# Sums over the state-query products of one sequence moved from VectorE to TensorE, products halved by heads, engine orders rewritten

## The edit

`SUM_ON_PE` names the second sequence (r = 1) of both blocks. For it the outer products and the state-query products are laid out key channel first, and `sum_heads` adds the eight key channels as eight 128x128 products with the identity that accumulate in PSUM; in block 1 the product of `inter` comes first in the same accumulation, in place of a ninth term. The first sequence is still summed on VectorE. `apply` and `reduce` now each handle half of the heads (for r = 1, `apply` half of the key channels), with a semaphore count for each half, so that `prefix` of block 1 waits for its half of the state bank alone. All four engine lists are written anew: among other things `x_shift.0` and `x_eps.0` stand ahead of the rotation of the keys, `route.0` ahead of `gate.0.0`, and `sum_heads.1.1` between `project_out.0.1` and `turn_xm.0.0`. The lists are cut here.

```diff
@@ -38,8 +38,9 @@
 KV = HH * DH * DH
 OUTER_ON_DVE = ((0, 0, 1),)
 KEYS, QUERIES = 0, 1
-SUM_ON_PE = ()
+SUM_ON_PE = ((0, 1), (1, 1))
 ROOT_ON_ACT = (("y", 0), ("ln2", 0), ("y2", B - 1))
+BY_DVE = tuple(r for r in range(R) if (1, r) not in SUM_ON_PE)
 TABLE_ON_DVE = ((0, 0), (0, 1))
 SMALL = (("affine", 2), ("count", E), ("bias", E), ("turn", B * 2 * DH), ("decay", B * 2 * H))
 HIGH_ON_DVE = (True, False)
@@ -75,54 +76,55 @@
     pe="""
-        warm.2 warm.2 warm.2 warm.2 centre_wk centre_wv project.0.0 centre_wq project_v.0 project.0.1 project_v.1
-        project.1.0 sum_kv prefix.0.0.0 project.1.1 prefix.0.0.1 warm.0 warm.0 warm.0 prefix.0.1.0 centre_wo
-        prefix.0.1.1 turn_q prefix.1.0.0 inter prefix.1.0.1 prefix.1.1.0 turn_ret.0.0 prefix.1.1.1 project_out.0.0
-        turn_ret.0.1 project_out.0.1 warm.1 warm.1 warm.1 warm.1 warm.1 warm.1 warm.1 warm.1 warm.1 warm.1 turn_xm.0.0
-        turn_xm.0.1 warm.1 warm.1 warm.1 warm.1 gate.0.0 route.0 turn_ret.1.0 turn_ret.1.1 gate.0.1 up.0.0 gate.0.2
-        up.0.1 project_out.1.0 project_out.1.1 gate.0.3 up.0.2 up.0.3 gate.0.4 turn_comb.0 up.0.4 gate.0.5 up.0.5
...
+        warm.2 warm.2 warm.2 warm.2 centre_wk centre_wv project.0.0 centre_wq project_v.0 project.0.1 warm.0
+        project_v.1 project.1.0 sum_kv prefix.0.0.0 project.1.1 prefix.0.0.1 centre_wo warm.0 warm.0 prefix.0.1.0
+        turn_q prefix.0.1.1 inter prefix.1.0.0 sum_heads.0.1 prefix.1.0.1 turn_ret.0.0 prefix.1.1.0 project_out.0.0
+        turn_ret.0.1 prefix.1.1.1 project_out.0.1 warm.1 warm.1 warm.1 sum_heads.1.1 turn_xm.0.0 warm.1 turn_xm.0.1
+        warm.1 warm.1 warm.1 warm.1 route.0 turn_ret.1.0 turn_ret.1.1 gate.0.0 up.0.0 gate.0.1 up.0.1 project_out.1.0
...
     dve="""
-        make_sel table_dve.0.0 x_stats.0 wv_head_sums x_aggr.0 centre_wv_heads x_spread.0 table_dve.0.1 rotate.0.0
-        x_recip.0 rotate_sum.0.0 x_stats.1 x_shift.0 rotate.0.1 x_aggr.1 rotate_sum.0.1 x_shift.1 x_eps.0
-        outer_dve.0.0.1 mask_kv x_recip.1 rotate.1.1 x_eps.1 apply.0.0 rotate_sum.1.1 reduce.0.0 apply.0.1
-        head_var.0.0 reduce.0.1 head_recip.0.0 scale_heads.0.0 head_var.0.1 apply.1.0 head_recip.0.1 scale_heads.0.1
-        reduce.1.0 y_recip.0.0 apply.1.1 y_recip.0.1 first_residual.0.0 first_residual.0.1 reduce.1.1 ln2_recip.0.0
-        ln2_recip.0.1 norm_x1.0.0 norm_x1.0.1 head_var.1.0 head_var.1.1 xm_high_dve.0.0 xm_high_dve.0.1 xm_low.0.0
...
+        make_sel table_dve.0.0 x_stats.0 wv_head_sums x_aggr.0 centre_wv_heads x_shift.0 x_spread.0 rotate.0.0
+        x_recip.0 x_eps.0 rotate_sum.0.0 table_dve.0.1 x_stats.1 rotate.0.1 x_aggr.1 rotate_sum.0.1 outer_dve.0.0.1
+        mask_kv x_eps.1 x_shift.1 rotate.1.1 x_recip.1 apply.0.0.0 rotate_sum.1.1 apply.0.0.1 reduce.0.0.0 apply.0.1.0
+        apply.0.1.1 reduce.0.0.1 apply.1.0.0 head_var.0.0 reduce.1.0.0 head_recip.0.0 scale_heads.0.0 head_var.0.1
+        apply.1.0.1 head_recip.0.1 scale_heads.0.1 reduce.1.0.1 apply.1.1.0 y_recip.0.0 apply.1.1.1 first_residual.0.0
+        y_recip.0.1 first_residual.0.1 ln2_recip.0.0 head_var.1.0 norm_x1.0.0 ln2_recip.0.1 norm_x1.0.1 head_recip.1.0
+        xm_high_dve.0.0 head_var.1.1 xm_high_dve.0.1 xm_low.0.0 xm_low.0.1 scale_heads.1.0 head_recip.1.1
+        scale_heads.1.1 logits.0 best.0 score_gap.0 best_index.0 one_hot.0 hidden.0.0 hidden.0.1 hidden.0.2
...
@@ -260,7 +262,7 @@
 
         PER = dict(
             x_st=1, x_mv=1, x_var=1, x_recip=1, eps_done=1, shift_done=1, k_ps=1, q_ps=1, v_ps=1, v_sb=R,
-            pre_ps=R * HALVES, qs_done=R, q_ab=1, q_done=1,
+            pre_ps=R * HALVES, qs_done=R * HALVES, q_ab=1, q_done=1,
             sq_done=R, gnv_done=R, root_done=R, gnr_done=R, retn_done=R, rett_ps=R, rett_sb=R,
             wo_ps=R, y_var=R, x1_done=R, ln2_var=R, xm_done=R, xmt_ps=R,
             xmlo_done=R, lg_ps=1, lg_sb=1, top_done=1, idx_done=1, gap_done=1, th_done=1, prob_done=1,
@@ -326,15 +328,23 @@
 
             return (sems["q_done"], b + 1) if n == QUERIES else (sems[f"k{b}_done"], 1)
 
-        def summed(b, r):
+        def summed(b, r, h=HALVES - 1):
 
             here = (b, r) in SUM_ON_PE
             same = [(c, q) for c in range(B) for q in range(R) if ((c, q) in SUM_ON_PE) == here]
-            return sems["ret_pe" if here else "ret_dve"], same.index((b, r)) + 1
+            if here:
+                return sems["ret_pe"], same.index((b, r)) + 1
+            return sems["ret_dve"], same.index((b, r)) * HALVES + h + 1
 
         def result(b, r):
 
-            return (bank_v[:, 2 * P:3 * P], bank_k[:, 0:P])[r] if b == 0 else ret_sb[:, r, :]
+            if b == 0:
+                return (bank_v[:, 2 * P:3 * P], bank_k[:, 0:P])[r]
+            return state[r][:, 4 * P:5 * P] if (b, r) in SUM_ON_PE else ret_sb[:, r, :]
+
+        def applied(b, r, h):
+
+            return sems["qs_done"], (b * R + r) * HALVES + h + 1
 
         def tile(t):
             return slice(t * P, t * P + P)
@@ -464,7 +474,7 @@
                 if b == 0:
                     pe.wait_ge(sems["const_upto"], 1)
                 else:
-                    pe.wait_ge(sems["qs_done"], r + 1)
+                    pe.wait_ge(*applied(0, r, h))
                 pe.wait_ge(*outers(b, r, h))
                 mm(state[r][:, half(h)], upto_now[:, :], kv[b][r][h][:, :], start=True, stop=True
                    ).then_inc(sems["pre_ps"], 1)
@@ -480,12 +490,18 @@
 
             def sum_heads(b, r):
 
-                pe.wait_ge(sems["qs_done"], upto("qs_done", b, r + 1))
+                pe.wait_ge(*applied(b, r, HALVES - 1))
                 pe.wait_ge(sems["const_ident"], 1)
-                pe.wait_ge(sems["v_sb"], R if r == 0 else 2 * R)
-                pe.wait_ge(*((sems["kvs_done"], 1) if r == 0 else (sems["k_sb"], 1)))
+                pe.wait_ge(sems["kvs_done"], 1)
+                if b == 0:
+                    if r == 1:
+                        pe.wait_ge(sems["v_sb"], 2 * R)
+                        pe.wait_ge(sems["k_sb"], 1)
+                else:
+                    pe.wait_ge(sems["qt_sb"], 1)
+                    mm(result(b, r), q_t[:, r, :], kv_sum[:, r, :], start=True, stop=False)
                 for u in range(DH):
-                    m = mm(result(b, r), ident[:, :], qs[:, r, tile(u)], start=(u == 0), stop=(u == DH - 1))
+                    m = mm(result(b, r), ident[:, :], qs[:, r, tile(u)], start=(b == 0 and u == 0), stop=(u == DH - 1))
                 m.then_inc(summed(b, r)[0], 1)
 
             def turn_q():
@@ -499,7 +515,7 @@
 
                 pe.wait_ge(sems["qt_sb"], 1)
                 pe.wait_ge(sems["kvs_done"], 1)
-                for r in range(R):
+                for r in BY_DVE:
                     m = mm(bank_q[:, tile(R + r)], q_t[:, r, :], kv_sum[:, r, :], start=True, stop=True)
                 m.then_inc(sems["inter_ps"], 1)
 
@@ -576,7 +592,7 @@
                 if b == 0 and n in PIECE_STARTS:
                     pe.wait_ge(sems["up_lo"], PIECE_STARTS.index(n) + 1)
                 if m == 0:
-                    pe.wait_ge(sems["qs_done"], R + 1)
+                    pe.wait_ge(*applied(1, 0, 1))
                 if m >= 2:
                     pe.wait_ge(*up_used((m - 2) // UNITS, (m - 2) % UNITS))
                 split_product(bank_up[m % 2][:, 0:N], w_up[0], w_up[1], tile(n), b).then_inc(sems["up_ps"], 1)
@@ -587,7 +603,7 @@
                     pe.wait_ge(sems["ct_sb"], upto("ct_sb", b))
                 if b == 0 and j == 0:
                     pe.wait_ge(sems["sel_done"], 1)
-                    pe.wait_ge(sems["qs_done"], 2 * R)
+                    pe.wait_ge(*applied(1, 1, 0))
                 else:
                     pe.wait_ge(sems["cbc_done"], upto("cbc_done", b, j))
                 mm(bank_c[:, 0:N], sel[:, tile(j)], comb_t[b][:, :], start=True, stop=True).then_inc(sems["c_ps"], 1)
@@ -598,7 +614,7 @@
                     pe.wait_ge(sems["ld_downs"], 16)
                     pe.wait_ge(sems["ct_sb"], upto("ct_sb", b))
                     if b == 0:
-                        pe.wait_ge(sems["qs_done"], 2 * R)
+                        pe.wait_ge(sems["retn_done"], upto("retn_done", 1))
 
                 alone = bank_out[b][0] is not bank_out[b][1]
                 mm(bank_out[b][r][:, tile(r)], hid[n][:, tile(r)], w_down[:, tile(n)],
@@ -669,10 +685,11 @@
             def take_inter():
 
                 act.wait_ge(sems["inter_ps"], 1)
-                for r in range(R):
+                for r in BY_DVE:
                     act.wait_ge(*summed(0, r))
-                activate(qs[:, :, :].rearrange("p r (n u) -> p r n u", u=DH + 1)[:, :, :, DH],
-                         bank_q[:, R * P:].rearrange("p (r n) -> p r n", r=R), Copy).then_inc(sems["inter_sb"], 1)
+                for r in BY_DVE:
+                    i = activate(qs[:, r, :].rearrange("p (n u) -> p n u", u=DH + 1)[:, :, DH], bank_q[:, tile(R + r)], Copy)
+                i.then_inc(sems["inter_sb"], 1)
 
             def head_square(b, r):
```

(79 more changed lines are left out.)

## The computation

```python
# retention layer, on layernorm(x)
Q, K, V = (einsum('bsd,hud->bshu', x, W) for W in (WQ, WK, WV))
Q, K = xpos_rotate(Q), xpos_rotate(K)
QK = einsum('bihd,bjhd->bhij', Q, K)
D = decay_mask(s, 1.0 - 2.0 ** (-5.0 - arange(h)))     # causal
R = einsum('bhij,bjhd->bihd', QK * D[None], V)
y = group_norm(R, gamma, beta, h) @ WO
x = x + layernorm(y)
# expert layer, on layernorm(x)
scores, idx = top_k(flat @ router_w.T + router_bias, 2)
combine = zeros.at[rows, idx].add(softmax(scores))
hidden = silu(gate_all) * up_all                       # per expert
out = einsum('nk,nkd->nd', combine, down_all) + shared_expert(flat)
x = x + layernorm(out)
```

## Where the time went without the edit

| | |
|---|---|
| median of 3 runs | 59.41 us (59.27 to 60.33) |
| the profiled execution | 59.39 us; span 57.4 us on its slowest core (56.6 to 57.4 us over the cores) |
| busy: PE, DVE, ACT, POOL | 49.6, 39.2, 33.3, 37.6 us |
| `apply`, L877, 128x1024, x4 | 4.8 us, mean 1209 ns |
| `prefix`, L469, 128x512, 16 records for 8 products | 8.1 us |
| granted clock | 9 tenths or more in all slices |

### Its profile

One profiled execution on the slowest core, in us unless ns is written; L12 is line 12 of the kernel. 1 busy time (PEld: TensorE's weight loads), 2 busy tenths in 40 slices (PEclk: granted clock), 3 DMA queues, 4 the chain that ended last, 5 costly groups with the idle time before them and its releaser, 6 DMA issues. The chain is left out here.

```text
span 57.4 us, 1163 instructions; the slowest of 8 cores (56.6 to 57.4 us)
## 1 busy us (share of the span) xinstructions
PE 49.6 (86%) x328; PEld 42.2 (73%) x328; DVE 39.2 (68%) x125; ACT 33.3 (58%) x100; POOL 37.6 (66%) x65
## 2 busy tenths in 40 slices
PE   1999999999999939839999998999999999999200
PEld 1877979466462419729999887999899999999100
DVE  0805799999999999999693885192502556575930
ACT  4402964571364984749887984865874756492400
POOL 5999409999999999400029595587968649972000
PEclk9999999999999999999999999999999999999999
DMA  0697999920000000000000000000000000000202
GB/s 0 160 265 200 259 274 273 295 106 0 0 0 0 0 6 0 11 0 6 0 0 0 0 0 6 0 11 0 0 0 0 0 0 0 0 11 0 91 1 91
DMA packets 1158, 2.97 MB, mean 52 GB/s; under 512 B 128, under 2 KB 384, under 8 KB 1152
## 3 DMA queue, kind: packets, MB, share of 16 engines
q1 hardware_dynamic: 1152, 2.89, 17.8%
HBM read 2.63 MB, written 0.26 MB: 50 GB/s over the span
## 5 line engine op out<-in xcount | busy, mean ns | idle before, releaser
L745 ACT ACTIVATE cbc<-state 128x256 f32<-128x256 f32 x16 | 6.1, 383 | 4.8 <-PE state L593 4.6
L770 POOL TENSOR_TENSOR kv<-qk,v 128x512 f32<-128x512 f32 x7 | 7.3, 1066 | 2.2 <-ACT v L642 2.1
L469 PE MATMUL state<-kv,upto_now 128*128 128x512 f32 x16 | 8.1, 598 | 0.1
L986 DVE TENSOR_TENSOR hid<-state,part 128x256 f32<-128x256 f32 x8 | 3.4, 424 | 5.2 <-POOL part L1150 3.3
L1150 POOL TENSOR_TENSOR hid<-part,cbc 128x256 f32<-128x256 f32 x8 | 5.8, 732 | 1.6 <-ACT cbc L745 1.4
L1150 POOL TENSOR_TENSOR part<-sil,cbc 128x256 f32<-128x256 f32 x8 | 5.8, 735 | 1.5 <-ACT cbc L745 1.5
L604 PE MATMUL state<-w_down,hid 128*128 128x128 f32 x36 | 6.2, 279 | 0.0
L536 PE MATMUL state<-xm_hi,w_up 128*128 128x256 f32 x18 | 5.8, 323 | 0.0
L418 PE MATMUL state<-zeros 128*128 128x256 f32 (+1 forms) x14 | 4.6, 491 | 1.2 <-POOL zeros L1024 1.2
L593 PE MATMUL state<-comb_t,sel 128*128 128x256 f32 x16 | 5.4, 335 | 0.0
L604 PEld LDWEIGHTS state<-w_down,hid 128*128 128x128 f32 x36 | 5.1, 190 | 0.1
(11 more groups left out here) (192 smaller groups left out, 154.3 us busy)
## 6 DMA issues: line engine op xcount, KB each, us to landing
g_in<-in_gates SPq DMA_DIRECT2D x1, 584.0 KB, 8.2
u_in<-in_ups SPq DMA_DIRECT2D x1, 576.0 KB, 9.0
w_down<-in_downs SPq DMA_DIRECT2D x1, 576.0 KB, 10.1
third<-in_third SPq DMA_DIRECT2D x1, 320.0 KB, 5.8
second<-in_second SPq DMA_DIRECT2D x1, 257.0 KB, 3.7
first<-in_first SPq DMA_DIRECT2D x1, 256.0 KB, 2.7
result<-x SPq DMA_DIRECT2D x2, 128.0 KB, 1.9
```

The lines of the kernel that those rows point to most:

```text
L469: mm(state[r][:, half(h)], upto_now[:, :], kv[b][r][h][:, :], start=True, stop=True).then_inc(sems["pre_ps"], 1)
L745: activate(cbc[j][:, :], bank_c[:, 0:N], Copy).then_inc(sems["cbc_done"], 1)
L770: return engine.tensor_tensor(kv[b][r][h][:, :].rearrange("p (h v u) -> p h v u", v=DH, u=DH), k.unsqueeze(2).broadcast_to([P, HH, DH, DH] ...
L986: tt(dst[:, :], bank_up[(b * UNITS + n) % 2][:, 0:N], other[:, :], ALU.mult).then_inc(up_used(b, n)[0], 1)
```

## A guess before measuring

Retention was taken as bound by VectorE's chain to the first low part of xm, with TensorE busy without a gap afterwards; 59.4 - 0.5 - 0.4 - 0.2 = 58.3 us, range 57.3 to 59.5 us.

## Measured

Faster: a run takes 0.83% less time than it did.

| | before | changed |
|---|---|---|
| median, 20 runs each | 59.40 us (59.20 to 60.33) | 58.99 us (58.62 to 59.48) |
| ratio to before | | 0.9917, 95% interval 0.9895 to 0.9938 |
| profiled execution; slowest core | 59.39 us; 57.4 us | 59.39 us; 57.6 us |
| busy PE, DVE, ACT, POOL | 49.6, 39.2, 33.3, 37.6 us | 50.0, 37.4, 31.9, 37.7 us |

The account below looks back on a forecast made before the run.

Parts of the forecast that it names:

- the sums and halves: Retention part: second sequence's reductions leave VectorE for TensorE and operations are halved; 0.5 us gained before the first xm turn.
- small operations issued earlier on VectorE: Before the first turn of xm, issuing operations like a 128x2 addition earlier on VectorE may save 0.4 us.
- the other new orders: Router ahead of the gates and other reordering, valued at 0.2 us gained, with TensorE's work there taken as unchanged.
- the router ahead of the gates: Expert part: valued together with the other new orders at 0.2 us gained, TensorE's work being unchanged.
- the stall at 12.44 us: On VectorE, a 128x2 operation, called an addition, stood for 0.75 us; earlier issue of such operations might save 0.4 us.
- 1.9 us less work on VectorE: Retention: two reductions leaving VectorE free 2.4 us net of overlap; halving six operations adds 0.5 us in all.
- 1.9 and 2.2 us of sums on TensorE: The second sequence's sums return as 8 and 9 TensorE products, priced at 0.24 us each.
- the last state product of block 1: Retention, TensorE: expected near 22.4 us, then second sum and three warm products to about 24.8 us, then first xm turn.
- the second sequence's norm of block 0: Retention: held back by the first sum on TensorE, so that step should end about where it did.

## Review

### Why the prediction was right about the direction and wrong about the size

The prediction was 58.3 us: 59.4 less 0.5 us for the sums and halves in retention, 0.4 us for small operations issued earlier on VectorE, and 0.2 us for the other new orders. The kernel took 58.99 us, 0.8% (0.6 to 1.1%) under before. The direction and the range held; the gain was under half of what was forecast. Three steps failed: the 0.5 us for the sums and halves measured about 0.1 us, the 0.2 us for the new orders was a cost of 0.2 us, and a wait that the new ScalarE list makes, about 0.4 us, stood in no term.

**The main cause: the new head of VectorE's list brought the gain, the sums only paid for the new lists, and two new orders gave much of it back.** By stages, as means over the cores, the first state-query product started 0.73 us sooner (12.05 against 12.78 us). The stretch from it to the last low part of xm grew from 13.59 to 13.96 us by a wait in ScalarE's new list: with that taken away (the values and the turned queries of block 1 copied earlier, a kernel that takes 58.52 us) it was 13.53 us. The expert part grew from 26.82 to 27.06 us. Undone one at a time in the 58.52 us kernel, the head of VectorE's list (up to the first product) cost 0.8 us (59.32 us), and the sums, with VectorE adding again and warm products in their place on TensorE, cost 1.7 us (60.19 us). So nothing that can be measured remains of the gain without the first, and less than nothing without the second: the new lists need the sums on TensorE to come out even.

**Missed: the new orders don't bring 0.2 us, they cost.** I took TensorE's work in the expert part to be unchanged, and so valued the router ahead of the gates at a small gain. The logits did come 0.35 us sooner after the low part of xm (1.00 against 1.35 us), but the stretch up to the last down product grew from 26.82 to 27.06 us; with the old expert lists it was 26.80 us and the kernel took 58.60 us. Where in that stretch TensorE loses the 0.26 us stays open; on the slowest cores it was idle for 0.36 us of it, against 0.25 us before.

**Missed altogether: the list of ScalarE.** I followed VectorE and TensorE through the retention part and never asked what stands ahead of block 1's values. The new list puts a conversion there that waits for the up weights. On the slowest core ScalarE stood for 3.24 us, GpSimd then for 1.97 us and VectorE for 1.71 us, so that the first product of block 1 started at 17.46 us, though VectorE was free at 15.75 us. With the values and the turned queries moved ahead of the other conversions that idle was 0.18 us and the kernel took 58.52 us; with the values alone moved it took 59.02 us. The kernel before had the same conversion behind the values. As the Trainium skill says in "TensorE: Matmul & The Clock Gate", section "Architectural detail: the array is 16× 32×32, not 1× 128×128", ScalarE's queue is strictly first in, first out; the trace agrees, as nothing behind the waiting conversion ran in those 3.24 us. The wait differs from core to core: the stretch was 13.53 us on the core that had least of it and 15.05 us on the slowest.

**Right in kind, small in size: the small operations on VectorE.** The forecast was 0.4 us. The first state-query product started 0.73 us sooner, and putting the old head back in the 58.52 us kernel cost 0.8 us. In the kernel before (VectorE, then GpSimd):

```profile
8.67 0.93 DVE L794 SCALAR_TENSOR_TENSOR shift<-x_mv,root_eps 128x2 f32<-128x2 f32 x1
...
12.44 0.75 DVE L810 TENSOR_TENSOR ln_e<-ln_v,eps_t 128x2 f32<-128x2 f32 x1
...
12.10 1.06 POOL L770 TENSOR_TENSOR kv<-qk,v 128x512 f32<-128x512 f32 x1
```

`x_shift.0` and `x_eps.1` took 0.93 and 0.75 us for two numbers per partition, where others of their kind took 0.15 us. The change didn't remove all of it: `x_eps.1` still took 0.53 us on seven of the eight cores. As means over the cores the two went from 0.84 and 0.74 us to 0.22 and 0.49 us, 0.9 us less. Both have two inputs in SBUF and end when GpSimd's running operation ends (12.44 + 0.75 = 13.19 against 12.10 + 1.06 = 13.16); a reciprocal with one input took 0.15 us in the middle of a GpSimd operation. In the Trainium skill, "SBUF — State Buffer", section "SBUF: two separate sides", a VectorE operation with two SBUF inputs and a GpSimd operation that reads SBUF lock each other out for a whole instruction; the trace agrees, to 0.03 us. I had priced the stall at 12.44 us, which I called an addition and which is the multiplication `x_eps.1`, and not looked for the second, at 8.67 us. The account of the change above has `x_shift.0` and `x_eps.0` ahead of the keys' rotation; only `x_shift.0` stands there, `x_eps.0` behind the first part of it.

**Wrong in size: the sums.** I put 1.9 us less work on VectorE against 1.9 and 2.2 us of sums on TensorE, in series, and netted 0.5 us. VectorE's work fell by 1.8 us, and the sums measured 1.95 us for eight products and 2.3 us for the nine, so the prices were right. Net of the ScalarE wait, the stretch from the first product to the low part of xm went from 13.59 to 13.53 us, which is no gain. The step that failed is the last state product of block 1: I had it end near 22.4 us, 0.6 us sooner than before, with the second sum and the first turn of xm behind it. Counted from the first product it came no sooner, and the turn only 0.2 us sooner. The kernel before, then the 58.52 us kernel:

```profile
13.11 1.21 DVE L877 TENSOR_TENSOR qs<-state,qk 128x1024 f32<-128x1024 f32 x1
...
21.77 1.20 DVE L877 TENSOR_TENSOR qs<-state,qk 128x1024 f32<-128x1024 f32 x1
```

```profile
12.29 0.67 DVE L900 TENSOR_TENSOR qs<-state,qk 128x512 f32<-128x512 f32 x1
...
21.57 0.69 DVE L894 TENSOR_TENSOR qs<-state,qk 128x512 f32<-128x512 f32 x1
...
22.31 0.49 PE L506 MATMUL state<-kv_sum,q_t 128*128 128x128 f32 x2
22.64 1.95 PE L508 MATMUL state<-qs,ident 128*128 128x128 f32 x16
24.42 0.27 PE L552 MATMUL bank_v<-ident,xm 128*128 128x128 f32 x1
```

The last state product ended 9.97 us after the start of the first (22.26 less 12.29), against 9.86 us before (22.97 less 13.11); the turn started 12.13 us after it, against 12.30 us (25.41 less 13.11). The nine products held that turn back for 0.3 us, as its input was ready at 24.09 us. By luck the sum of two terms came out all the same: without the ScalarE wait the low part of xm ended 0.95 us sooner than before (25.42 against 26.37 us, means), where 0.5 and 0.4 us had been forecast, but 0.89 us of it was the earlier first product.

Behind this zero stand two large terms. With the sums on VectorE under the new lists the stretch is 15.02 us, so the sums are worth 1.5 us, and the new lists and halves without them cost 1.4 us; no run separates the lists from the halves. VectorE, which was busy for 13.52 of its 13.59 us before, was busy for 14.65 us of 15.02, and with the sums on TensorE for 12.53 us of 13.52 (each on its slowest core): 1.1 us more work by the lists and halves, 2.1 us less by the sums, and 1.0 us in which it stood idle. The rows of the kernel with the sums on VectorE show the order's cost. There the reciprocals of the second layernorm start at 25.52 us, 12.80 us after the first product; in the kernel before they start at 24.73 us, 11.62 us after it, and in the 58.52 us kernel at 23.37 us, 11.08 us after it.

```profile
12.72 0.67 DVE L902 TENSOR_TENSOR qs<-state,qk 128x512 f32<-128x512 f32 x1
...
16.02 0.68 DVE L917 TENSOR_REDUCE bank_v<-qs 128x64 f32<-128x512 f32 x1
...
17.80 0.68 DVE L902 TENSOR_TENSOR qs<-state,qk 128x512 f32<-128x512 f32 x1
...
24.20 1.40 DVE L917 TENSOR_REDUCE ret_sb<-qs 128x64 f32<-128x576 f32 x2
25.52 0.16 DVE L939 RECIPROCAL ln_r<-ln_s 128x1 f32<-128x1 f32 x1
```

Both halves of the second sequence's products now stand ahead of the last half of the first sequence's sum, which ended 3.98 us after the first product (16.70 us), against 2.67 us before. The first half of block 1's products, at 17.80 us, and its reduction now stand ahead of block 0's norm. That order suits a norm that has to wait for a sum on TensorE; with the sum on VectorE it only delays it. The two reductions of block 1 ahead of the reciprocals cost no more than in the kernel before, where one of 1.34 us stands there.

In the 58.52 us kernel, with the sums on TensorE, the second sequence's norm of block 0 is still late, where I had it end about where it did: its heads are scaled at 19.98 us where the first product starts at 12.29 us, 7.7 us later, against 20.23 less 13.11, 7.1 us, in the kernel before. From the end of the product, at 15.67 us, to the square of its sum on ScalarE, at 18.24 us, 2.6 us pass there; in the kernel before it was 1.4 us (16.91 to 18.27 us), with the sum on VectorE.

**What I had not weighed: the sums as load on TensorE.** The new lists hold fewer warm products. With the sums taken out and nothing in their place TensorE was busy for 1.72 of 4.00 us, the granted clock fell to 0.58 and later 0.50 (1.2 GHz), and the kernel took 63.51 us. With warm products in their place, and the two copies early on ScalarE, the clock held at 0.987 or more on all cores of the profiled execution.

### What to carry to other kernels

When orders are rewritten, look in every engine's list for an instruction that waits on a load, and ask what behind it the other engines need: here one conversion put ahead of two short copies stopped three engines in a row, and moving only one of the copies brought nothing. Work moved to another engine is priced by the chain, in the order that it is given, and not by the busy time that it frees; undo it alone, with the other engine's load kept, before saying what it was worth. A small operation that takes many times its usual time points at another engine: compare its end with the ends on that engine.

### What the runs showed of the hardware

- With the sums back on VectorE and nothing in their place on TensorE the granted clock fell to 0.58 and 0.50 and the kernel took 63.51 us; with warm products in their place, and ScalarE's list the only other difference, the clock held and it took 60.19 us.
- Operations of VectorE on 128x2 numbers with two inputs in SBUF took 0.93, 0.91, 0.75 and 0.53 us when they ended with an operation of GpSimd's, and 0.13 to 0.15 us at the shortest; one with a single input took 0.15 us in the middle of a GpSimd operation.
- An outer product on GpSimd with the key channel first took 1.16 us against 1.07 to 1.10 us with the head first; the new layout costs GpSimd up to 0.1 us for each of the four products that use it.
